# Score matmuls of 256 columns in place of 512 in an attention kernel

## The diff under test

The score matmuls are issued over stretches of 256, 256, 256, 256 and 330 columns, in place of 512, 512 and 330. Each stretch still accumulates its 6 matmuls one after another, two stretches now share each of the first two banks, and the signal to VectorE still comes with the last matmul. The tiles, the waits and the other engines' code are unchanged.

```diff
+SPANS = ((0, 256), (256, 512), (512, 768), (768, 1024), (1024, N))
...
                 def scores(t, b):
                     pe.wait_ge(q_ready, h * TILES + t + 1)
                     pe.wait_ge(biased, after(h * TILES + t))
-                    for n0 in range(0, N, BANK):
-                        n1 = min(n0 + BANK, N)
+                    for n0, n1 in SPANS:
                         for n, (dc, (i, j)) in enumerate((dc, ij) for dc in range(DC) for ij in TERMS):
                             last = nc.tensor.matmul(score[:, n0:n1], q2[b][i][:, dc, :], k2[j][:, dc, n0:n1],
                                                     start=n == 0, stop=n == 5)
```

## The program it belongs to

```python
# x: (1354, 256), adj: (1354, 1354), Wq, Wk, Wv: (256, 2048), Wout: (2048, 256), float32
q = (x @ Wq).reshape(8, 1354, 256)
k = (x @ Wk).reshape(8, 1354, 256)
v = (x @ Wv).reshape(8, 1354, 256)
a = jnp.einsum('hnd,hmd->hnm', q, k) * 256 ** -0.5
a = a + adj + adj
mask = adj == 0.0
a = jnp.where(mask, -1000000.0, a)
a = jax.nn.softmax(a, axis=-1)
a = jnp.where(mask, 0.0, a)
out = jnp.einsum('hnm,hmd->hnd', a, v)
out = out.transpose(1, 0, 2).reshape(1354, 2048)
return layernorm(x + out @ Wout)
```

## The kernel as it stood

| | before |
|---|---|
| median of 3 runs | 1025.05 us (1024.67 to 1026.03) |
| span of the profiled execution | 1022.9 us |
| PE busy | 1008.8 us, 99% |
| PEld (weight loads) busy | 901.1 us, 88%, 5902 loads |
| DVE busy | 551.5 us, 54% |
| ACT busy | 386.9 us, 38% |
| score matmuls, line 649 | 1584, 32% of the chain that ended last |

### Profiler output for the unedited kernel

The page is one execution under the profiler, slowest core; times in us unless marked ns, Lnnn a source line. Parts: engine busy times, 40 slices in busy tenths (PEclk is TensorE's granted clock), DMA queues, the critical chain, the costliest instruction groups (busy, mean ns, idle before and its releaser), DMA issues.

```text
span 1022.9 us, 15153 instructions
## 1 busy us (share of the span) xinstructions
PE 1008.8 (99%) x5902; PEld 901.1 (88%) x5902; DVE 551.5 (54%) x881; ACT 386.9 (38%) x455; POOL 162.5 (16%) x207
## 2 busy tenths in 40 slices
PE   7999999999999999999999999999999999999997
PEld 6999999988888888888888888888888898889886
DVE  5300001699875557555665566556655665566556
ACT  4333334433353335333533343334333443344332
POOL 0000000422221121112111211121112111211110
PEclk9999999999999999999999999999999999999999
DMA  8534476780130013001300120012001200100001
GB/s 295 222 154 208 181 308 248 294 268 6 55 119 0 0 55 119 0 0 54 114 5 0 54 103 15 0 54 91 27 0 54 82 37 0 54 0 0 0 0 54
DMA packets 16881, 85.21 MB, mean 83 GB/s; under 512 B 1286, under 2 KB 6042, under 8 KB 14052
## 3 DMA queue, kind: packets, MB, share of 16 engines
q1 hardware_dynamic: 16868, 85.05, 22.3%
HBM read 50.38 MB, written 34.66 MB: 83 GB/s over the span
## 4 chain that ended last, share of the span: by engine, by line
PE 97%; DVE 1%; DMA 1%; issue 0%; ACT 0%; SPq 0%; POOL 0%; POOLq 0%
PE ps L649 32%; PE ps L667 21%; PE ps L635 18%; PE ps L669 11%; PE ps L657 10%; PE ps L692 6%; DMA land<-in_wk 1%; DVE acc L550 0%; DVE acc L533 0%; ACT pt_hi L403 0%; DVE wk_lo L466 0%; ACT wk_hi L359 0%; DVE stats L539 0%; SPq L225 0%; POOL acc L290 0%
## 5 line engine op out<-in xcount | busy, mean ns | idle before, releaser
L667 PE MATMUL ps<-v,pt_hi 128*128 128x512 f32 (+1 forms) x968 | 346.6, 399 | 0.0
L403 ACT ACTIVATE pt_hi<-ps 128x1408 fp32r<-128x1408 f32 x88 | 118.5, 1347 | 406.7 <-PE ps L657 406.7
L669 PE MATMUL ps<-v,pt_lo 128*128 128x256 f32 (+1 forms) x968 | 270.6, 280 | 0.0
L509 DVE CUSTOM_DVE_ANT_0 prob<-ps,edge,floor 128x1354 f32<-128x1354 f32 x88 | 143.0, 1625 | 159.6 <-issue 159.6
L667 PEld LDWEIGHTS ps<-v,pt_hi 128*128 128x128 f32 (+1 forms) x968 | 177.5, 183 | 41.0
L649 PE MATMUL ps<-k_lo,q_hi 128*128 128x512 f32 x528 | 194.6, 369 | 0.0
L649 PE MATMUL ps<-k_hi,q_hi 128*128 128x512 f32 x528 | 194.3, 368 | 0.0
L649 PE MATMUL ps<-k_hi,q_lo 128*128 128x512 f32 x528 | 193.9, 367 | 0.0
L516 DVE TENSOR_TENSOR pt_lo<-ps,pt_hi 128x1408 fp32r<-128x1408 f32 x88 | 142.9, 1624 | 74.6 <-ACT pt_hi L403 74.6
L669 PEld LDWEIGHTS ps<-v,pt_lo 128*128 128x128 f32 (+1 forms) x968 | 179.0, 185 | 0.0
L317 POOL TENSOR_TENSOR q_hi<-qraw,zeros 128x256 fp32r<-128x256 f32 x88 | 70.7, 804 | 632.8 <-PE ps L649 632.8
(11 more groups left out here) (73 smaller groups left out, 1004.9 us busy)
## 6 DMA issues: line engine op xcount, KB each, us to landing
kraw<-k_spill SPq DMA_DIRECT2D x8, 1354.0 KB, 6.1
qraw<-q_spill SPq DMA_DIRECT2D x8, 1354.0 KB, 6.0
vraw<-v_spill SPq DMA_DIRECT2D x8, 1354.0 KB, 6.0
k_spill<-out_buf SPq DMA_DIRECT2D x4, 1804.0 KB, 5.7
v_spill<-out_buf SPq DMA_DIRECT2D x4, 1804.0 KB, 5.7
q_spill<-out_buf SPq DMA_DIRECT2D x4, 1804.0 KB, 5.7
edge<-in_adj SPq DMA_DIRECT2D x10, 677.0 KB, 10.6
k_spill<-out_buf SPq DMA_DIRECT2D x2, 1808.0 KB, 9.2
```

The lines of the kernel that those rows point to most:

```text
L403: nc.scalar.activation(pt2[b][0][:, :], ptp, ACT.Copy).then_inc(pt_hi, 1)
L509: nc.vector.tensor_tensor_reduce(out=prob[b][:, 0:N], in0=score, in1=edge[t][:, :], scale=2.0, scalar=floor[:, t:t + 1], op0=ALU.add, op1= ...
L667: nc.tensor.matmul(pv[b][0:rows, :], hi, v2[:, k, :, :].rearrange("p i n -> p (i n)"), start=k == 0, stop=False)
L669: last = nc.tensor.matmul(pv[b][0:rows, 0:D], lo, v2[:, k, 0, :], start=False, stop=k == TILES - 1)
```

## Forecast, written ahead of the run

TensorE was taken to bound the kernel through its score matmuls' pace. Between 2.6 us given back and 2.6 us lost, a little on the fast side, the forecast was 1024.5 us, between 1019 and 1033.

## Timing with the edit

Change in run time: +0.55%.

The kernel after the change takes 1030.68 us (median of 4 runs, 1029.64 to 1032.39), the kernel before beside it 1025.07 us: a ratio of 1.0055, with a 95% interval of 1.0041 to 1.0068. It is 5.6 us slower. The span of the profiled execution grew from 1022.9 to 1030.4 us.

The account below looks back on a forecast made before the run.

Parts of the forecast that it names:

- Where the time is set: TensorE at the score matmuls: it ends 97% of the chain of waits, so only the pace of these matmuls counts.
- The count: Score matmuls: 24 of 256 columns replace 12 of 512 per tile, 1056 more matmuls over 88 tiles.
- The pace of 256 columns: Score matmuls: one every 0.115 us, as in the value projection; two take 0.230 us, giving back 2.6 us in all.
- the slower of these two cases: Score matmuls of 256 columns over the keys start every 0.1175 us instead, making the sum +2.6 us.
- The pace of 512 columns: Score matmuls before the change: one of 512 columns starts every 0.2325 us.
- What follows the scores: The eleven transposes behind the scores: not delayed by a run of short matmuls, 1.20 us as behind the projection.
- The way to a slower end: Score matmuls: fixed cost of 0.009 us each, about 9.5 us, ending at 1034.5 us; slower by over 0.2% had chance 0.31.
- the likeliest case: Whole kernel: 1024.5 us, between giving back 2.6 us and losing 2.6 us, a little on the fast side.

## Review

### Why the prediction was wrong

The change makes the kernel slower by 5.6 us, and the cause is that two score matmuls of 256 columns take longer than one of 512: 0.2390 us where the whole took 0.2324 us, 1056 times over, on the engine that makes up 97% of the chain that ended last. That is 7.0 us in the score matmuls, and 6.6 us in the loop over the heads (810.6 to 817.2 us from the first to the last score matmul). With only one of the two banks split, and so half of the matmuls added, that loop grew by 3.2 us and the kernel by 0.24% in place of 0.55%. Another order of the banks, the same keys in every stretch, other weights of the same size, or the 330 columns first left a tile's scores at 3.78 to 3.79 us, where they were 3.69 us.

- Where the time is set: right. I said that TensorE bounds the kernel and only the pace of its score matmuls counts. Its share of the chain is 97% before and after, and the other engines' busy times are unchanged within 1 us.
- The count: right. 88 tiles with 12 added matmuls are 1056, and 6958 less 5902 is that.
- The pace of 256 columns: wrong, and the step that failed. I took it from the value projection, 0.115 us a matmul, so that two would take 0.230 us against 0.2325 us and give back 2.6 us, and I centred the forecast between that and a loss of 2.6 us. Over the keys a matmul of 256 columns starts every 0.119 us (a mean of 0.1195 us), which is also more than the 0.1175 us that I put into the slower of these two cases without a row for it. The projection's pace is no property of the width: with score weights of 64 columns, or with pieces of the keys as score weights, the projection itself, of which no operand was changed, took 5.65 and 5.66 us for 48 matmuls (0.118 us each) in place of 5.47 us. So the pace of unchanged instructions can shift by 0.004 us a matmul with what else is issued, more than the 0.0025 us a pair that the forecast was made of, and one faster stream was a weak price for another.
- The pace of 512 columns: right. I used 0.2325 us, from eight starts in one tile; over all 88 tiles the mean is 0.2324 us, and 0.231 us in the later tiles of a head.
- What follows the scores: right. The eleven transposes take 1.20 us as before.
- The way to a slower end: right in kind, too dear in size. I named a fixed cost of each matmul over the keys, 9 ns from a line through 330 and 512 columns, and 9.5 us in all. It was 6.6 ns and 7.0 us in the scores. Over all tiles the 330 column matmuls take 0.1527 us, 0.6 ns more than a straight line through the 256 and 512 column ones gives, and from there to no columns is a long way: the line through 330 and 512 columns leaves 8.1 ns, or 9 ns by the rounded starts of one tile. The end that I worked out from it, 1034.5 us, lay above the range that I gave.
- The range held the time, 1030.7 us between 1019 and 1033, but the likeliest case, 1024.5 us, was on the faster side of the kernel before, and the kernel became slower. Of the two ways, the one read from matmuls over the same operands deserved the greater weight.

The Trainium skill, page "TensorE: Matmul & The Clock Gate", section "Wait — 56ns, not 53.3ns?", gives the spacing of back-to-back matmuls at the upper clock as the columns over 2.4 GHz and about 2.5 ns more, fixed for each matmul; by it the 1056 added matmuls would cost an estimated 2.6 us. The direction agrees with the traces; the size does not. Here, with a load of 128x128 weights ahead of each, 512 columns take 232 ns where that gives 216, 256 columns 119 ns where it gives 109, and an added matmul costs 6.6 ns.

What is shown is that the cost goes with the number of matmuls and stays with other bank order, other keys and other weight tiles. Most of it lies inside the stretches: between two starts of one stretch, two matmuls of 256 columns take 5.9 ns more than one of 512. Where in TensorE the 6 to 7 ns arise is not shown, nor why the value projection runs the same width 5 to 6 ns a matmul faster. Weights of half the width, which also halve the rows written, took a third of them away (3.75 in place of 3.78 us a tile). That may be the load, the rows written, or a shift of pace such as the projection shows; no run separates the load from the matmul, since the profile has a load ahead of every matmul (6958 of each).

### What to carry to other kernels

Where TensorE runs without a gap, issue the widest matmuls that a PSUM bank holds: here splitting had a price per matmul though the columns were the same and nothing waited longer. Price it from matmuls of both widths in the same stream and with the same operands, and not from the fastest stream of that width elsewhere in the kernel. When the new width does not exist there, a cost line through the widths that do gives the sign (here 8 to 9 ns for 6.6 ns measured), and a run with half of the change shows whether the cost goes with the number.

### What the runs showed of the hardware that was not expected

- The same matmuls ran at one of two steady paces. The projection's 48 took 5.45 to 5.47 us in the kernels before and after, and 5.65 to 5.66 us in the two kernels with other score weights, though its own instructions were the same.
- The order of stretches alone is worth time. With the 330 columns first, the same 30 score matmuls took the same 3.78 us, but the unchanged product with the values behind the transposes took 3.88 us in place of 3.82 us and kept another rhythm of starts from its first matmuls to its last, and the kernel went to 1.0119 of before, with an interval that lies wholly above that of the change.
- Weight loads shown as 188 ns long follow each other every 114 to 119 ns, at the pace of the matmuls: their length in the profile is not the rate at which they can be issued.
